# GpSimd takes the own-row product and two copies from VectorE in the first mixing output stage of a graph network

### What does this kernel compute?

```python
xn = _layernorm(x, axis=-1)
x = x + _L0_gnn_ref(xn, ...) + _L0_mix_ref(xn[None], ...)[0]

def _L0_gnn_ref(x, W, att_src, att_dst, bias, edge_index):
    ...
    alpha = e_exp / (e_sum[dst] + 1e-16)
    out = jax.ops.segment_sum(h[src] * alpha[:, :, None], dst, num_segments=N)
    return out.reshape(N, H * C) + bias

def _L0_mix_ref(...):
    ...
    ret = out + bias
    h = jax.nn.gelu(ret @ w1 + b1, approximate=False)
    return h @ w2 + b2 + bias
```

### What was edited?

The product of the chunk's own rows with `pself` goes from VectorE to GpSimd, one chunk ahead, into two buffers `ys` in turn. GpSimd also copies the residual's scales in (`sc`) and the normalization's scales out (`stats`). VectorE's reciprocal goes behind the addition of pU, and a drain is taken away and another put in. GpSimd's loop is unrolled four times in place of two.

```diff
--- before.py
+++ after.py
@@ -1152,6 +1152,8 @@
         sc = sb("sc", [R, 2, 2, 2])
         ya = sb("ya", [R, 2, C])
         yb = sb("yb", [R, 2, C])
+        ys = sb("ys", [R, 2, 2, C])
+        s_ys, s_sca = sem("b0_selves"), sem("b0_all_scales")
         xx = sb("xx", [R, 2, 2, C])
         x1 = sb("x1", [R, 2, 2, C])
         xn1 = sb("xn1", [R, 2, 2, C])
@@ -1289,19 +1291,49 @@
                 nc.gpsimd.memset(mhalf[:, :], -0.5)
                 pool.drain()
 
-                def step(u, s, lo, hi):
+                def scales(u, s, lo):
+                    if lo >= 2:
+                        hold(pool, s_xx, u - 1)
+                    elif lo == 0:
+                        hold(pool, s_sca, 1)
+                    nc.gpsimd.tensor_copy(sc[:, s, :, :], sc_all[:, bass.ds(u * 2, 2), :]).then_inc(s_sc, 1)
+
+                def selves(u, q, s, lo):
+                    loaded(pool, u, q, lo)
+                    if lo >= 2:
+                        pool.wait_ge(s_rd, u - 1)
+                    pool.nop(nofuse=True)
+                    nc.gpsimd.tensor_tensor(
+                        out=ys[:, s, :, :].rearrange("p t (h c) -> p t h c", h=H0),
+                        in0=ht[q][:, :, 0:C].rearrange("p t (h c) -> p t h c", h=H0),
+                        in1=pself[:, bass.ds(u * 2, 2), :].unsqueeze(3).broadcast_to([R, 2, H0, D0]), op=ALU.mult)\
+                      .then_inc(s_ys, 1)
+
+                def kept(u, s):
+                    hold(pool, s_rn, u + 1)
+                    nc.gpsimd.tensor_copy(stats[:, bass.ds(u * 2, 2), :], rn[:, s, :, :])
+                    pool.drain()
+
+                def step(u, q, lo, hi):
+                    s = q % 2
+                    if lo == 0:
+                        selves(0, 0, 0, 0)
+                        scales(0, 0, 0)
+                    if hi <= CHUNKS - 2:
+                        selves(u + 1, (q + 1) % 4, 1 - s, lo + 1)
+                        scales(u + 1, 1 - s, lo + 1)
                     hold(pool, s_var, u + 1)
                     nc.gpsimd.tensor_tensor(out=rn[:, s, :, 0], in0=ve[:, :], in1=mhalf[:, :], op=ALU.pow)\
                       .then_inc(s_rstd, 1)
-                sweep(pool, CHUNKS, step)
+                    if lo >= 1:
+                        kept(u - 1, 1 - s)
+                    if lo == CHUNKS - 1:
+                        kept(u, s)
+                        pool.drain()
+                sweep(pool, CHUNKS, step, 4)
 
             @block.vector
             def _(v):
-                def scales(u, s, lo):
-                    if lo >= 2:
-                        v.wait_ge(s_xx, u - 1)
-                    nc.vector.tensor_copy(sc[:, s, :, :], sc_all[:, bass.ds(u * 2, 2), :]).then_inc(s_sc, 1)
-
                 def summed(u, s):
                     v.wait_ge(s_xT, u + 1)
                     nc.vector.tensor_tensor(out=env["x1sum"][:, :], in0=env["x1sum"][:, :], in1=xsum[:, s, :], op=ALU.add)\
@@ -1312,16 +1344,13 @@
                     v.wait_ge(s_rstd, u + 1)
                     nc.vector.scalar_tensor_tensor(out=rn[:, s, :, 1], in0=mv[:, s, :, 0], scalar=-1.0,
                                                    in1=rn[:, s, :, 0], op0=ALU.mult, op1=ALU.mult).then_inc(s_rn, 1)
-                    v.drain()
-                    nc.vector.tensor_copy(stats[:, bass.ds(u * 2, 2), :], rn[:, s, :, :])
 
                 def step(u, q, lo, hi):
                     s = q % 2
                     if lo == 0:
                         nc.vector.tensor_scalar(sc_all[:, :, 0], stats[:, :, 0], 1.0, None, ALU.add)
                         nc.vector.tensor_copy(sc_all[:, :, 1], stats[:, :, 1])
-                        v.drain()
-                        scales(0, 0, 0)
+                        v.drain().then_inc(s_sca, 1)
                         nc.vector.tensor_copy(ones3[:, :], ones[0:3, 0:R])
                         nc.vector.memset(env["x1sum"][:, :], 0.0)
                         nc.vector.tensor_tensor(out=crow[:, 0, :], in0=crow[:, 2, :], in1=crow[:, 3, :], op=ALU.add)
@@ -1342,25 +1371,18 @@
                             nc.vector.scalar_tensor_tensor(out=crow3[:, t, :], in0=cpart[:, 2, :], scalar=ident[0:3, 2:3],
                                                            in1=crow[:, 0, :], op0=ALU.mult, op1=ALU.add)
                         v.drain().then_inc(s_z, 1)
-                    if hi <= CHUNKS - 2:
-                        scales(u + 1, 1 - s, lo + 1)
-                    loaded(v, u, q, lo)
                     v.wait_ge(s_U, u + 1)
                     v.wait_ge(s_g, u + 1)
                     nc.vector.tensor_tensor(out=dn[:, :, :], in0=pH[0:R, s, 2 * CH:2 * CH + 2 * H0].rearrange("p (t h) -> p t h", t=2),
                                             in1=pself[:, bass.ds(u * 2, 2), :], op=ALU.add).then_inc(s_dn, 1)
-
-                    nc.vector.tensor_tensor(
-                        out=ya[:, :, :].rearrange("p t (h c) -> p t h c", h=H0),
-                        in0=ht[q][:, :, 0:C].rearrange("p t (h c) -> p t h c", h=H0),
-                        in1=pself[:, bass.ds(u * 2, 2), :].unsqueeze(3).broadcast_to([R, 2, H0, D0]), op=ALU.mult)
-                    v.drain()
-                    nc.vector.reciprocal(dn[:, :, :], dn[:, :, :])
-                    nc.vector.tensor_tensor(out=yb[:, :, :], in0=ya[:, :, :],
+                    v.wait_ge(s_ys, u + 1)
+                    nc.vector.tensor_tensor(out=yb[:, :, :], in0=ys[:, s, :, :],
                                             in1=pU[:, s, :].rearrange("p (t c) -> p t c", t=2), op=ALU.add)
                     v.drain().then_inc(s_rd, 1)
+                    nc.vector.reciprocal(dn[:, :, :], dn[:, :, :])
                     if lo >= 1:
                         finish(u - 1, 1 - s)
+                    v.drain()
                     nc.vector.tensor_tensor(
                         out=ya[:, :, :].rearrange("p t (h c) -> p t h c", h=H0),
                         in0=yb[:, :, :].rearrange("p t (h c) -> p t h c", h=H0),
```

### Where does the old version spend its time?

How to read it: one execution, slowest core, us unless ns; L and a number is a source line. 1 busy time by engine, 2 the same in 40 slices (tenths; PEclk the granted TensorE clock), 3 DMA queues, 4 the chain that set the end, 5 groups by cost and what they waited for, 6 DMA issues and landing times. The chain is left out here.

```text
span 3325.8 us, 78133 instructions
## 1 busy us (share of the span) xinstructions
PE 2842.0 (85%) x22728; PEld 2196.8 (66%) x22728; DVE 2251.3 (68%) x6165; ACT 1467.8 (44%) x4662; POOL 1823.7 (55%) x1962
## 2 busy tenths in 40 slices
PE   6778888787888788699996999999999999888399
PEld 4567777777777766588884555555555555578387
DVE  5577777777777677466666777777777777867522
ACT  5333333333333156333333655655565566348122
POOL 3577777777777601011115776666666677711254
PEclk9799999999998899899997999999999999999699
DMA  6544444444444457432324444443344444446221
GB/s 191 167 114 113 116 113 113 112 116 113 114 112 119 122 166 197 114 87 80 92 69 116 118 113 103 104 104 102 101 104 104 103 109 110 125 117 192 59 52 47
DMA packets 330288, 375.91 MB, mean 113 GB/s; under 512 B 179374, under 2 KB 236790, under 8 KB 329946
## 3 DMA queue, kind: packets, MB, share of 16 engines
q0 software_dynamic: 89712, 230.26, 25.6%
q1 hardware_dynamic: 238666, 140.84, 16.3%
q10 hardware_dynamic: 1696, 2.62, 0.2%
HBM read 310.75 MB, written 62.84 MB: 112 GB/s over the span
## 5 line engine op out<-in xcount | busy, mean ns | idle before, releaser
L1971 POOL DMA_INDIRECT e_rows<-tab,e_ix x804 | 759.9, 945 | 342.5 <-issue 220.8
L581 POOL DMA_INDIRECT e_rows<-tab,e_ix x805 | 761.1, 945 | 251.6 <-issue 219.6
L982 PE MATMUL e_pU<-e_ohp,e_rows 128*128 128x128 f32 x3340 | 451.7, 297 | 3.7 <-DVE e_ohp L833 3.1
L982 PEld LDWEIGHTS e_pU<-e_ohp,e_rows 128*128 128x128 f32 x3340 | 439.5, 214 | 5.5 <-DVE e_ohp L833 3.7
L2153 DVE TENSOR_TENSOR e_msg<-e_pW,e_rows 128x384 f32<-128x384 f32 x834 | 422.1, 548 | 0.0
L2207 PE MATMUL e_pW<-e_w,e_hT 64*128 64x256 f32 x1668 | 321.8, 435 | 79.1 <-DVE e_oh L2138 39.0
L2221 PE MATMUL e_pU<-e_msg,e_oh 128*32 128x128 f32 (+1 forms) x6672 | 373.7, 311 | 9.2 <-DVE sum L2110 8.3
L695 ACT CAST e_ohT<-e_pT 64x640 bf16<-64x640 f32 x167 | 114.4, 685 | 562.4 <-PE e_pT L963 551.2
L2221 PEld LDWEIGHTS e_pU<-e_msg,e_oh 128*32 128x32 f32 x6672 | 242.8, 112 | 132.1 <-issue 71.8
L2151 DVE TENSOR_TENSOR e_msg<-e_pW,e_rows 128x256 f32<-128x256 f32 x417 | 175.7, 421 | 223.2 <-PE e_pW L2207 214.8
L963 PE MATMUL e_pT<-ident,e_oh 128*64 128x128 f32 x835 | 134.7, 298 | 203.8 <-DVE e_oh L488 181.4
(11 more groups left out here) (453 smaller groups left out, 5543.8 us busy)
## 6 DMA issues: line engine op xcount, KB each, us to landing
e_rows<-tab,e_ix POOLq DMA_INDIRECT x1609
xnT<-f_xnT SPq DMA_DIRECT2D x25, 250.0 KB, 3.1
e_xk<-xnT SPq DMA_DIRECT2D x25, 250.0 KB
xnT<-b_xT SPq DMA_DIRECT2D x25, 250.0 KB, 2.9
m_xnT<-xnT SPq DMA_DIRECT2D x25, 250.0 KB
xnT<-m_xT SPq DMA_DIRECT2D x25, 250.0 KB, 2.7
ffn_norm<-xnT SPq DMA_DIRECT2D x25, 250.0 KB
tab<-f_hrow SPq DMA_DIRECT2D x25, 227.5 KB
```

The costliest lines, as they stand in the source:

```text
L581: nc.gpsimd.indirect_dma_start(out=rows[:, s, j, :], out_offset=None, in_=env["tab0"], in_offset=bass.IndirectOffsetOnAxis(ap=at[:, j:j + ...
L982: nc.tensor.matmul(pU[:, s % 2, 2 * W * k:2 * W * (k + 1)], rows[:, s, j, 128 * k:128 * k + 128], ohp[:, s % 3, j, 2 * k:2 * k + 2, :], st ...
L1971: nc.gpsimd.indirect_dma_start(out=rows[:, r % PER, j, :], out_offset=None, in_=env["tab1"], in_offset=bass.IndirectOffsetOnAxis(ap=at[:, ...
```

### What were the times without the change?

| | |
|---|---|
| time, median of 3 (lowest, highest) | 3322.39 us (3320.39, 3339.33) |
| profiled execution, its span | 3327.86 us, 3325.8 us |
| share of the span busy: PE, DVE, ACT, POOL | 85%, 68%, 44%, 55% |
| the stage `back0`, first to last instruction | 1183.4 to 1355.9 us |
| one chunk in its middle (L1350 at 1300.11, 1306.54, 1312.93) | 6.4 us |
| busy from 1250 to 1300 us: PE, DVE, ACT, POOL | 42.5, 39.9, 34.6, 5.0 us |
| granted TensorE clock from 1200 to 1340 us | 1.00 |
| POOL L1294, the power, 25 times: mean | 748 ns |

### Did it help?

Change in run time: +0.88%.

The kernel became slower: 3358.02 us, median of 10 runs (3336.5 to 3367.19), against 3328.41 us for the kernel before (10 runs, 3320.39 to 3339.33). The ratio is 1.0088, with a 95% interval of 1.0068 to 1.0109. Nine of the ten runs lie between 3354.86 and 3367.19; the one at 3336.5 has no trace, and why it was quicker stays open.

What follows compares the result with a forecast made beforehand. The prediction took VectorE to set the stage's pace at 6.4 us per chunk, with a ScalarE and TensorE loop nearly as long. It summed 3322 - 5 + 2 = 3319 us, range 3304 to 3335.

Steps and rivals of the forecast that it cites:

- a second loop over ScalarE and TensorE: Changed stage: gelu, residual and normalized rows on ScalarE, then turn, transposes, hidden matmuls on TensorE, nearly as long as VectorE's 6.4 us.
- 0.2 us per chunk, 5 us in all: Normalized rows on ScalarE: with VectorE's scale early, ScalarE gains about 0.2 us per chunk, 24 x 0.2 = 5 us.
- I take 2 us back for this: GpSimd: 2 us added for its new chain, on which ScalarE's residual rows wait, and for VectorE and GpSimd hindering each other.
- near what the loop leaves free: GpSimd's chain of power, sums copy, product and scales copy: 2.5 to 3 us, said to about fit the loop's free time.
- TensorE's and ScalarE's own work does not change: Changed stage: the work of TensorE and ScalarE was taken as unchanged, with no time added or removed for it.
- The rival that it named: Product and VectorE's two-input operations block each other, 0.6 us per chunk, 25 x 0.6 = 15 us, 3337 us; no separate chance.
- The half of the rival that has VectorE's own scale late: One of the rival's two alternatives: VectorE's scale, rather than ScalarE's residual rows, comes 0.6 us late each chunk.
- a relief: VectorE loses the own-row product, two copies and idle before them, about 1.1 us per chunk or 28 us; little reaches the end.

### Why was the prediction wrong?

The main cause: the copy of the next residual scales stands behind the own-row product on GpSimd, and product, VectorE's addition and copy block one another, so that the scales that ScalarE's residual rows need are ready 3.55 to 3.85 us after the variance, where 2.59 to 2.95 us were measured without the blocking. ScalarE waits 14.6 us for them in the stage, TensorE behind it idles, and its clock falls, which costs about as much again. With the two calls on GpSimd exchanged, and all else kept, the kernel took 3322.87 us, 0.9988 of the kernel before, where the change as made is at 1.0088.

**VectorE sets the pace, but a second loop over ScalarE and TensorE is nearly as long: right.** The prediction read from the start of the normalized rows that 0.2 us per chunk, 5 us in all, were to be had and no more. With the scales in time most chunks take 6.2 us against 6.4, and the stage is 6.2 us shorter with the product on GpSimd and 5.1 us with it back on VectorE. That two kernels so different on VectorE end within 1.1 us of each other shows that VectorE no longer bounds the stage.

**The step that failed: "I take 2 us back for this", the price of GpSimd's new chain (power, copy of the sums, product, copy of the scales).** What it stood for cost about 33 us: the kernel as changed is 29.6 us above the one before it, and with the scales in time it is 3.3 us below; in the stage itself it is 30.2 us. Of the 39 us between the forecast of 3319 us and the measured 3358.02, 6 are not this step's: the forecast started at 3322 us, from three runs of the kernel before, whose median over ten is 3328.41. Three things were wrong in the step.

- The chain was put at 2.5 to 3 us, "near what the loop leaves free". That is its length without blocking: 2.59 to 2.95 us was measured with VectorE's sum held in PSUM, a wait of 0.44 us or more for VectorE ahead of the product included, and the product alone is 1.04 us, not 1.2. In the changed kernel it was 3.55 to 3.85 us, 0.9 to 1.0 us more, chunk by like chunk. The prediction had seen blocking in the trace of before (a power of 1.17 us in place of 0.69), but gave it no term in the chain. There it counts twice: the product is stretched from 1.04 to about 1.5 us, and the small copy behind it from 0.19 to 0.65 us, as it stands behind VectorE's addition, which the product had itself held up.
- "Near what the loop leaves free" was not a reason for 2 us but the warning. With a chain that just fits, what comes on top is all loss. In a loop over two chunks (variance, scales for the chunk after the next, residual rows, turn, hidden and output matmuls, the next variance but one), it is paid in every second chunk: 12 waits in 25 chunks, 1.2 us each. With TensorE's clock held at 1.00 by unread matmuls, the stage was 14.3 us longer than with the scales in time, about what these waits add up to.
- TensorE's clock had no place in the sum. Before the change TensorE's idle before the turn was 0.9 us per chunk and the clock 1.00; after it, behind idles of 2.0 to 2.2 us, in 9 chunks, part of the chunk's matmuls ran at 1.2 GHz. "TensorE's and ScalarE's own work does not change" was right as to the work, but not as to TensorE's time for it. With two unread matmuls per chunk in that idle time the clock was 1.00 again and the stage 15.9 us shorter, with the waits for the scales nearly as they were.

**The rival that it named, product and VectorE's operations blocking each other, was right as a mechanism, and short by the clock.** It was priced at 0.6 us per chunk, 15 us and 3337 us, and 1.2 us in every second chunk comes to the same: ScalarE waited 14.6 us for the scales. What came on top is the clock, 15.9 us of the stage. The half of the rival that has VectorE's own scale late did not happen: the normalized rows waited 3.6 us for it in the whole stage, 6.8 us before the change. Nor did VectorE's longer addition cost anything by itself: it took 1.3 us both in the slow kernel and in the fast one with the calls exchanged. A slip without weight: the prediction's own rows give VectorE a relief of 0.68 + 0.17 + 0.17 + 0.19 = 1.2 us per chunk, where it wrote 1.1.

"SBUF — State Buffer" of the Trainium skill, section "SBUF: two separate sides", says that VectorE and GpSimd share a pair of ports as an exclusive lock, which a VectorE operation with two inputs in SBUF takes against a GpSimd operation that reads SBUF; whichever starts first keeps it to its end. The traces agree: product 1.48 and addition 1.37 us with both of VectorE's inputs in SBUF, 1.04 and 0.69 us with one of them in PSUM; and VectorE's multiply, which began 0.11 us ahead of the product, took its usual 0.69 us. "GPSIMD Engine Reference" of the Trainium skill, section "Elementwise — side-by-side cycle accounting", has GpSimd 1.96 times as slow as VectorE in an addition of 2048 elements per partition; here, at 512, an unblocked product took 1.04 us against 0.68 us, 1.5 times.

### What carries over to other kernels?

When work moves to an idle engine, order its queue by who waits: what another engine reads next goes ahead of what is a chunk early. One exchanged pair of calls was worth 1% of the whole kernel here. Do not price the moved operation by its own length, but the chain behind it, with each neighbour that it blocks and is blocked by; an operand of VectorE held in PSUM lifted the block here. And where TensorE already idles near the end of each turn of a loop, ask what a longer idle does to its clock, as that can double the price.

### What did the runs show of the hardware?

- A copy of four elements per partition on GpSimd took 0.65 us in place of 0.19 us, although nothing in its own inputs was late: VectorE's addition, held up by the product, ended at 1313.09 and the copy at 1313.15. In the kernel with VectorE's sum in PSUM all copies of the scales took 0.18 to 0.25 us.
- Two matmuls more per chunk made the changed kernel faster, from 1.0088 to 1.0056 of the kernel before, with the clock at 1.00 and the waits for the scales nearly as they were. The clock fell behind nine idles of 1.99 to 2.17 us before the turn, but not at the same place: behind the 2.13 us at 1299.87 the turn itself took 0.95 us in place of 0.65, and behind the 1.99 us at 1315.37 the turn took 0.65 us and the hidden matmuls after it 3.31 us in place of 1.96. Behind the longest idle, 2.71 us at 1239.92, all of them ran at full clock, and so they did behind two of 1.4 and 1.5 us.
